# A graph network on one Trainium2 core: node rows and first weights loaded during the sort, and the last layer's bias added by VectorE

**Profiler page.** One profiled execution on the slowest core, in us unless ns is written; L12 is line 12 of the kernel. 1 busy time (PEld: TensorE's weight loads), 2 busy tenths in 40 slices (PEclk: granted clock), 3 DMA queues, 4 the chain that ended last, 5 costly groups with the idle time before them and its releaser, 6 DMA issues. The chain is left out here.

```text
span 5387.3 us, 76314 instructions
## 1 busy us (share of the span) xinstructions
PE 3301.4 (61%) x19122; PEld 2655.8 (49%) x19122; DVE 3119.9 (58%) x10921; ACT 2268.9 (42%) x6075; POOL 3455.6 (64%) x3528
## 2 busy tenths in 40 slices
PE   4877447777567774566636666466664777744445
PEld 4777425555345443454525555455543556533334
DVE  7766548888567776455554555444465666623334
ACT  5222148878334443344424444344434787700000
POOL 0777747775277772777637776577736777247773
PEclk9878768888778887555655555555555666655655
DMA  6333255444244442333323333333323444212222
GB/s 247 109 104 106 76 121 128 125 123 101 77 126 126 123 116 51 78 78 82 59 60 77 77 77 55 83 80 79 77 32 122 138 128 129 43 43 53 53 53 36
DMA packets 296429, 492.04 MB, mean 91 GB/s; under 512 B 118151, under 2 KB 202070, under 8 KB 290759
## 3 DMA queue, kind: packets, MB, share of 16 engines
q0 software_dynamic: 125952, 291.63, 22.5%
q1 hardware_dynamic: 170055, 195.53, 11.4%
HBM read 398.14 MB, written 88.83 MB: 90 GB/s over the span
## 5 line engine op out<-in xcount | busy, mean ns | idle before, releaser
L1006 PE MATMUL bank<-ring,O 128*128 128x264 f32 (+2 forms) x4400 | 1309.5, 452 | 393.7 <-DVE acc L904 365.8
L904 DVE TENSOR_TENSOR acc<-acc,bank 128x264 f32 (+2 forms) x2200 | 754.8, 343 | 1047.5 <-PE bank L1006 830.3
L1006 PEld LDWEIGHTS bank<-ring,O 128*128 128x128 f32 x4400 | 953.3, 276 | 670.3 <-DVE acc L904 520.7
L1052 ACT ACTIVATE Otmp<-iota_f,meta 128x128 bf16<-128x128 f32 x2200 | 694.3, 387 | 0.0
L845 POOL DMA_INDIRECT ring<-table_l0b,meta x440 | 452.8, 1029 | 257.7 <-issue 126.4
L890 DVE TENSOR_TENSOR ring<-ring 128x256 f32<-128x256 f32 (+1 forms) x1100 | 566.8, 524 | 67.8 <-ACT ring L1079 63.6
L1371 POOL DMA_INDIRECT ring<-table_l,meta x440 | 415.8, 945 | 276.8 <-ACTq L1360 143.0
L845 POOL DMA_INDIRECT ring<-table_l1a,meta x440 | 437.0, 993 | 226.5 <-issue 126.8
L845 POOL DMA_INDIRECT ring<-table_l0a,meta x440 | 450.6, 1024 | 189.8 <-issue 122.5
L268 POOL DMA_INDIRECT sorted_edges<-rec,dest x416 | 406.6, 978 | 254.1 <-DVE dest L353 128.0
L1172 POOL DMA_INDIRECT ring<-table_l,meta x440 | 420.5, 956 | 231.8 <-issue 133.8
(11 more groups left out here) (351 smaller groups left out, 6983.1 us busy)
## 6 DMA issues: line engine op xcount, KB each, us to landing
ODT<-dst_onehots SPq DMA_DIRECT2D x105, 640.0 KB
sorted_edges<-padt SPq DMA_DIRECT2D x20, 1452.0 KB, 30.7
ring<-sorted_edges SPq DMA_DIRECT2D x21, 1320.0 KB, 6.0
evr<-in_edge_attr SPq DMA_DIRECT2D x51, 512.0 KB
ring<-table_l,meta POOLq DMA_INDIRECT x880
dst_onehots<-ODT SPq DMA_DIRECT2D x21, 640.0 KB, 3.9
ring<-table_l0a,meta POOLq DMA_INDIRECT x440
ring<-table_l0b,meta POOLq DMA_INDIRECT x440
```

Of the source, the lines that this page charges most:

```text
L904: v.tensor_tensor(a, a, psS[t % 3][:, 0:WS], ALU.add).then_inc(ac_done.h, 1)
L1006: pe.matmul(psS[t % 3][:, 0:WS], O[gq % 3][:, i % 4, :], ring[:, slot(c, i), 0:WS], start=True, stop=True).then_inc(sg_done.h, 1)
L1052: ins = a.activation(tmp[:, i, :], iota_f[:, :], ACT.Abs, scale=-1.0, bias=e_ld[:, t + i:t + i + 1])
```

**Starting point.**

| what | us |
|---|---|
| median of 3 runs | 5392.41 (5387.24 to 5393.45) |
| the profiled execution's own time, and its span | 5389.1, 5387.3 |
| busy: TensorE matmul, VectorE, ScalarE, GpSimd | 3301.4, 3119.9, 2268.9, 3455.6 |
| mean granted TensorE clock | 0.671 |
| stretch 400 to 450 of the sort: TensorE, VectorE, ScalarE, GpSimd busy | 36.79, 32.75, 11.61, 38.12 |
| message stage | about 4677 to 4762 |
| result stage | about 5327 to 5387 |
| a VectorE add of 264 elements from a bank (L904), mean | 0.343 |

**Task.**

```python
x = _layernorm(x + _L0_gnn_ref(...))   # three GAT layers, heads x channels 4x64, 4x64, 1x128
x = _layernorm(x + _L1_gnn_ref(...))   # two GAT layers, 4x32
x = _layernorm(x + _L2_gnn_ref(...))   # edge attention with edge vectors and weights
x = _layernorm(x + _L3_gnn_ref(...))
# first layer of L0, and all of L3:
h = (x @ W).reshape(N, H, C); al_s = (h * a_src).sum(-1); al_d = (h * a_dst).sum(-1)
messages = relu(node_features[src] @ W1.T + b1)
agg = segment_sum(messages, tgt)
return relu((agg + node_features) @ W2.T + b2)
```

**Modification.**

- The counts of the sort share their memory with buffers of later stages, the node rows among them. As soon as the last starts are scanned, VectorE clears the last node block, and the sync engine loads the node rows and the first weights between two loads of edge vectors. VectorE prepares the weights at column 266 of the 416. The separate blocks that cleared and loaded the node rows are gone, and the first table begins with TensorE's turns. The class GatWeights is moved up unchanged.
- In the message and the result stage the bias lies in all 128 rows, one matmul a block is left, and VectorE adds the bias from the bank (one instruction for four blocks, one for the fifth). In the message stage ScalarE applies Relu afterwards in `Z`, one step later; in the result stage VectorE applies it as the max of the instruction that adds the residual.

```diff
--- before.py
+++ after.py
@@ -118,6 +118,74 @@
         def loaded(eng):
             eng.wait_ge(s_load, count["load"])
 
+        early = sb("early", [P, NB * EC // 2])
+        taken = [0]
+
+        def share_early(*shape):
+
+            n = math.prod(shape)
+            part = early[:, taken[0]:taken[0] + n]
+            taken[0] += n
+            assert taken[0] <= NB * EC // 2
+            names = "abc"[:len(shape)]
+            return part.rearrange(f"p ({' '.join(names)}) -> p {' '.join(names)}", **dict(zip(names, shape)))
+        X, small, wrow, own_z = share_early(NB, D), share_early(4, NB * 4), share_early(256), share_early(NB, 4)
+        adE = [share_early(3, RM) for i in range(2)]
+        asE, ld4 = share_early(RM), share_early(RM)
+        zT, fT, mlT = (share_early(P)[0:RM, :] for i in range(3))
+
+        s_prep = sem("next_weights_loaded")
+        prep_count = [0]
+
+        def loads_before(following):
+
+            if following:
...
+
+        W0a = GatWeights("l0a", D, T["L0_gnn_W0"], T["L0_gnn_as0"], T["L0_gnn_ad0"], T["L0_gnn_b0"], 64, 4, -1.0)
+
         rec_d = nc.dram_tensor("sorted_edges", [P * NT, RW_REC], f32).ap()
         rec_v = rec_d.rearrange("(p t) f -> p t f", p=P)
 
@@ -137,7 +205,7 @@
                 dest = sb2("dest", [P, EC], u32)
                 kb_b, ld_b = sb2("kb_b", [P, EC], bf16), sb2("ld_b", [P, EC], bf16)
                 OHI = sb2("OHI", [P, EC, NB], bf16)
-                CNT = sb2("CNT", [P, NB, EC], bf16)
+                CNT = early[:, :].bitcast(bf16).rearrange("p (b c) -> p b c", c=EC)
                 START = sb2("START", [P, NB, EC + 1])
                 bid = sb2("bid", [P, NB])
                 tot = sb2("tot", [P, NB])
@@ -160,6 +228,8 @@
 
                 s_in, s_const, s_padded, s_pool = sem("s_in"), sem("s_const"), sem("s_padded"), sem("s_pool")
                 s_pads = sem("pad_tile_ready")
+                s_clear, s_x = sem("counts_free"), sem("node_rows_loaded")
+                first_weights = loads_before(W0a)
                 s_ident, s_flt, s_turn, s_turned = (sem(n) for n in ("ident_ready", "inputs_as_float", "inputs_transposed", "inputs_stored"))
                 s_wt = sem("edge_weight_loaded")
                 s_hi = sem("high_onehot")
@@ -203,6 +273,12 @@
                         ev = T["edge_attr_128"]
                         sp.wait_ge(s_zero, 1)
                         for g in range(EC // 8):
+                            if g == 20:
+                                x = T["x"]
+                                sp.wait_ge(s_clear, 1)
+                                sp.dma_start(X[:, 0:NB - 1, :], x[0:(NB - 1) * P, :].rearrange("(b p) c -> p b c", p=P)).then_inc(s_x, 16)
+                                sp.dma_start(X[0:LASTN, NB - 1, :], x[(NB - 1) * P:N, :]).then_inc(s_x, 16)
+                                W0a.load(sp)
                             if g >= 3:
                                 sp.wait_ge(s_evt, 2 * (g - 3) + 2)
                             slot = g % 3
@@ -211,6 +287,7 @@
                                          ev[8 * g * P:(8 * g + n) * P, :].rearrange("(c p) f -> p c f", p=P)).then_inc(s_ev[slot], 16)
                             if n < 8:
                                 sp.dma_start(evr[slot][0:EREST, n, :], ev[(EC - 1) * P:E, :]).then_inc(s_ev[slot], 16)
+                        sp.wait_ge(s_x, 32)
 
                     @block.gpsimd
                     def _(g):
@@ -363,6 +440,12 @@
                                 v.wait_ge(s_rank, c - 3)
                             v.tensor_scalar(junk[c % 4][:, :], psX[c % 2][:, 0:P], dstf[:, c:c + 1], None, ALU.is_equal, ALU.add,
                                             accum_out=rank[:, c:c + 1]).then_inc(s_rank, 1)
+                            if c == 2 + NB:
+                                v.wait_ge(s_scan, 1 + 2 * NB)
+                                v.memset(X[:, NB - 1, :], 0.0).then_inc(s_clear, 1)
+                            if c == 16 * SB + 10:
+                                v.wait_ge(s_prep, first_weights)
+                                W0a.prepare(v)
                             if c % SB == 2 and c > SB:
                                 place(c // SB - 1)
                         place(NBAT - 1)
@@ -498,7 +581,6 @@
 
         setup()
 
-        X = sb("X", [P, NB, D])
         Z = sb("Z", [P, NB, 264])
         acc = sb("acc", [P, NB, 264])
         ring = sb("ring", [P, 3 * KM, 264])
@@ -519,10 +601,7 @@
         QKlo = Z[:, :, :].bitcast(bf16)[:, :, 0:129]
         xT5 = [carve(GB5, P) for i in range(2)]
         QKp = Z[:, :, :].rearrange("p b c -> p (b c)").bitcast(bf16)[:, 0:NB * 3 * 129].rearrange("p (b q c) -> p b q c", q=3, c=129)
-        small = sb("small", [P, 4, NB * 4])
-        wrow = sb("wrow", [P, 256])
         Vp = sb("Vp", [P, NB, 12], bf16)
-        own_z = sb("own_z", [P, NB, 4])
 
         F = sb("F", [RM, NCH, P + 2], bf16)
         FA = sb("FA", [RM, NCH, P], bf16)
@@ -535,10 +614,7 @@
         O = [sb(f"O{i}", [P, 4, P]) for i in range(3)]
         Otmp = [sb(f"Otmp{i}", [P, 4, P], bf16) for i in range(2)]
         Ob = [sb(f"Ob{i}", [P, 4, P], bf16) for i in range(2)]
-        adE = [sb(f"adE{i}", [P, 3, RM]) for i in range(2)]
-        asE = sb("asE", [P, RM])
-        ld4 = sb("ld4", [P, RM])
-        zT, fT, mlT, m1T, mT, wT, pT, mmT, neT = (sb(n, [RM, P]) for n in ("zT", "fT", "mlT", "m1T", "mT", "wT", "pT", "mmT", "neT"))
+        m1T, mT, wT, pT, mmT, neT = (sb(n, [RM, P]) for n in ("m1T", "mT", "wT", "pT", "mmT", "neT"))
         cdT = sb("cdT", [RM, 2])
         fw = [sb(f"fw{i}", [1, 4 * (KM + 1)]) for i in range(2)]
         bw = sb("bw", [1, 4 * KM + 1])
@@ -1577,28 +1603,21 @@
             return nc.dram_tensor(f"table_{w.name}", [NB * P, w.RW], f32).ap()
 
         def first_table(w):
-            loads_before(w)
             table = table_of(w)
             pr = Projection(X, D, WA, w.cols)
             with nc.Block() as block:
                 @block.sync
                 def _(sp):
-                    w.load(sp)
                     send_table(sp, table, w.RW)
 
                 @block.vector
                 def _(v):
-                    v.wait_ge(s_prep, prep_count[0])
-                    w.prepare(v)
-                    v.nop().then_inc(rows_ready.h, 1)
                     for b in range(NB):
                         pr.store(v, b, bias_row[:, 0:w.cols])
                     split_terms(v, w, True)
 
                 @block.tensor
                 def _(pe):
-                    rows_ready.stage(1)
-                    pe.wait_ge(rows_ready.h, rows_ready.at(0))
                     pr.multiply_all(pe, False)
 
                 @block.scalar
@@ -2044,20 +2063,18 @@
                 if g:
                     pe.wait_ge(self.stored.h, self.stored.at(g - 1))
                 for i in range(GB5):
-                    ins = pe.matmul(self.product(i), self.xT5[:, i, :], self.W, start=True, stop=self.bias is None)
-                    if self.bias is not None:
-                        ins = pe.matmul(self.product(i), ones[0:1, 0:P], self.bias, start=False, stop=True)
+                    ins = pe.matmul(self.product(i), self.xT5[:, i, :], self.W, start=True, stop=True)
                 ins.then_inc(self.made.h, 1)
 
-            def relu(self, a, g, to):
-                a.wait_ge(self.made.h, self.made.at(g))
+            def store(self, v, g, to):
+                v.wait_ge(self.made.h, self.made.at(g))
                 four, one = self.products()
-                a.activation(to[:, g * GB5:g * GB5 + 4, 0:D], four, ACT.Relu)
-                a.activation(to[:, g * GB5 + 4, 0:D], one, ACT.Relu).then_inc(self.stored.h, 1)
+                v.tensor_tensor(to[:, g * GB5:g * GB5 + 4, 0:D], four, bc(self.bias, 1, 4), ALU.add)
+                v.tensor_tensor(to[:, g * GB5 + 4, 0:D], one, self.bias, ALU.add).then_inc(self.stored.h, 1)
 
         first_steps, second_steps = ([sig(f"{n}{i}") for n in ("five_turned", "five_kept", "five_multiplied", "five_stored")]
                                      for i in range(2))
-        s_gelu, s_norm = sig("values_gelu"), sig("rows_normed")
+        s_gelu, s_norm, s_relu = sig("values_gelu"), sig("rows_normed"), sig("messages_ready")
 
         def root_of(a, g):
             x = small[:, 2, part5(g)]
@@ -2077,20 +2094,20 @@
         def message_table():
 
 
-            for x in (rows_ready, s_var, s_root, s_gelu, s_norm):
+            for x in (rows_ready, s_var, s_root, s_gelu, s_norm, s_relu):
                 x.stage(NG5)
             for x in (s_raw, s_tw):
                 x.stage(1)
             table = nc.dram_tensor("table_l3", [NB * P, D], f32).ap()
             values = GroupProjection(Yl, WA[:, 0, 0:D], None, 0, xT5[0], first_steps)
-            messages = GroupProjection(X, turnedW, brow[0:1, 2, 0:D], 4, xT5[1], second_steps)
+            messages = GroupProjection(X, turnedW, brow[:, 2, 0:D], 4, xT5[1], second_steps)
             share = own_z[:, :, 0:1]
 
```

(75 more changed lines are left out.)

**Predicted.** Each change was priced by what ends its wait, with VectorE pacing the message and last stages afterwards: 19.5 + 25 + 14 = 58 us less, hence 5334 us, range 5318 to 5352, with 0.95 for faster.

**Outcome.** The edit saved 1.1% of the run time.

The changed kernel takes 5332.61 us (median, 5327.86 to 5337.7) against 5392.18 us beside it: ratio 0.9892, 95% interval 0.988 to 0.9905, so some 58 us (51 to 65) or 1.1% faster; the two medians themselves lie 59.6 us apart. The profiled execution has a span of 5331.7 us against 5387.3, which is 55.6 us less, at a mean granted clock of 0.660 against 0.671.

What follows compares the result with a forecast made beforehand.

Steps and rivals of the forecast that it cites:

- Behind the sort: Between sort and first TensorE turn: loads and weight preparation done during the counts let TensorE start just behind the barrier, 19.5 us less.
- The preparation in the sort: In the sort: seven VectorE instructions, under 3 us, move into a stretch paced by GpSimd's issues; charged nothing.
- In the message stage: Message stage: no bias matmuls, Relu no longer blocks ScalarE, VectorE paces at 9 us a step at most; 25 us less.
- In the result stage: Last stage: VectorE paces; first group 4.6 us earlier, last one 14 us earlier, counted as 14 us less.
- the spacing of the groups: Last stage: groups about 7.7 us apart, 6.9 for the last two, instead of 9.4.
- The bias add: VectorE's new add in message and last stage: estimated at 1.0 us from 343 ns for 264 elements.
- The way to the other side: Elsewhere in the kernel: lower granted clock and slower scatter issues cost 75 us, giving 5409 us; slower had 0.02.
- The three forecast terms: Wait behind the sort 19.5 us, message stage 25 us, last stage 14 us; the prediction gave 58 us as their sum.

**Why the prediction was right: three separate waits, each priced by its own rows.**

The main cause of the 58 us is TensorE's time for the bias of the last layer: the two stages that apply it took 144.8 us before and 105.1 after, some 40 us less. Most of that time was lost because one-row bias matmuls alternated with full ones; with full rows in both, and as many matmuls, the two stages took 109.2 us. The rest of the gain is the wait for the node rows and the first weights behind the sort, some 19 us. With only the bias moved to VectorE the kernel took 5357.78 us against 5393.53 (ratio 0.9926, 40 us, 31 to 49); with only the loads during the sort it took 5378.68 (ratio 0.9968, 17 us, 11 to 24).

- **Behind the sort, 19.5 us were forecast.** The forecast said that the first turn of the node rows waited only for the clearing, the node load and the weight preparation. From the last scatter issue to that turn the kernel before took 25.1 us and four variants with its loads 24.0 to 24.9; every kernel with the early loads took 5.3. The step holds.
- **The preparation in the sort was charged with nothing.** GpSimd's scatter issues pace the sort, and the last one stood at 672.6 to 673.7 us in three kernels with early loads and at 673.0 to 675.4 in the five without. The step holds: no cost can be seen.
- **In the message stage 25 us were forecast, 24.5 came.** The forecast put it down to the bias matmuls and to the Relu that held ScalarE back, with VectorE as the pace afterwards, at 9 us a step at most. VectorE's steps took 7.8 us at most, without idle time from 4675.2 to 4711.7; at the two ends of the stage it still waited for TensorE. TensorE's products with one-row bias matmuls took 7.2 us a group, without them 2.5. Taking the matmuls out alone shortened the stage from 84.8 to 62.7 us; moving the Relu alone to 81.6. But with VectorE's add there, the later step was worth 13.0 us (73.3 us with add and Relu in the step of the products, 60.3 one step later). So the forecast was right to count both, and the matmuls are the larger cause.
- **In the result stage 14 us were forecast, 15.3 came.** VectorE became the pace, as said. The 14 is not what its own steps give: 4.6 us for the first group, and four intervals of 7.7, 7.7, 6.9 and 6.9 us in place of 9.4 each, add up to 13.0. So part of the agreement is luck. The term that was mis-sized is the spacing of the groups, 29.2 us in all, where the residual adds stand 6.4, 7.4, 6.7 and 6.7 us apart, 27.1 in all. The first interval holds no scaling of an earlier group, which the sum had charged to it.
- **The bias add was estimated at 1.0 us a group** and took 0.69 and 0.28.
- **The way to the other side**, a lower granted clock and slower scatters that cost 75 us, did not come. The mean granted clock was 0.660 to 0.668 in four executions of the changed kernel and 0.655 to 0.665 in nine later ones of the kernel before. Between the first turn and the message stage the changed kernel's trace is 7.1 us longer than that of the kernel before, though, and no term of the forecast stood for this stretch. Over all traces this stretch took 3984.3, 3988.0 and 3990.7 us with the early loads and 3976.4 to 3988.9 in five without them, so the ranges overlap. Whether some 5 us are given back there stays open.

The three forecast terms add up to 58.5 us, and the same three on the two traces to 59.6. The stretches that the forecast left out took back 4.0 us in these traces, so that the total fits to within a few us, which is no better than the spread of the runs.

The forecast took the time of a group's products, about 7.2 us, from the rows and did not ask why five more matmuls cost 4.7 us when five products cost 2.5. In the kernel before, with only the one row of ones replaced by the identity over 128 rows against the bias in all rows, the same number of matmuls took 4.3 us a group (five pairs at 0.85 us) at a granted clock of 0.50. Both stages fell from 84.8 and 60.0 to 65.6 and 43.6 us, with a higher granted clock in both, and the kernel took 5356.6 us against 5398.49 in one execution of each. So most of the gain, 35.6 of 39.8 us, can be had without fewer matmuls and without VectorE: what cost the time was one-row matmuls alternating with full ones. An estimate with 5.0 us a group at the old clock had put the two stages at 74 and 49 us, which would be 21.8 of the 35.6 us. How much is the spacing and how much the higher clock was not taken apart by a run, and why a one-row matmul opens the gap stays open.

The Trainium skill, page "TensorE: Matmul & The Clock Gate", section "Why this matters for your kernels", says that a single matmul over 32 rows takes the same time as one over 128. The records of one matmul agree: in a pair of the kernel before, the one-row matmul and the full one both last 0.79 us. But where the two alternate, a pair takes 1.45 us against 0.85 with full rows in both at the same clock, and for such a stream the measurement decides.

**What to carry to other kernels.**

A bias added by a one-row matmul between full ones is not a small matmul: price it by the spacing of the pairs in the timeline, and try the identity against a bias held in all rows, or an add by an engine with idle time. When the add moves to the engine that paces the stage, put it one step behind the products: here that step was worth 13.0 us. Loads that stand in blocks of their own behind a long stage can be moved into it once a buffer is free early enough: here 18.7 to 19.8 us of wait went, and no cost showed in the sort.

**What the runs showed of the hardware.**

- Weights of one row between weights of 128: each weight load stood 0.23 us behind the end of the one ahead, which no engine released, and a pair took 1.45 us. With 128 rows in both there is no such gap: 0.85 us at the same granted clock of 0.50. The records show TensorE and its weight load both busy 4.61 of 5 us there, so loads and matmuls overlap. The gaps were seen only where the two row counts alternate; one-row matmuls by themselves were not measured.
- The TensorE that was busy for the larger share had the lower clock. In the message stage of the kernel before (first stretch) TensorE was busy 45.1 of 56 us and had 0.50, the 1.2 GHz level; with full rows (second stretch) it was busy 22.7 of 37 us and had 0.77, a mean over times at that level and at 2.4 GHz. Each line gives the stretch, then the busy time of each engine and how many records it holds.

```profile
core 0: us, PE busy (x) PEld busy (x) DVE busy (x) ACT busy (x) POOL busy (x), PEclk, DMA share, GB/s
4703.00:4759.00 56.00, 45.12 (x135) 31.82 (x135) 20.05 (x42) 16.32 (x33) 0.00 (x0) 0.50 0.08 24
```

```profile
4705.00:4742.00 37.00, 22.66 (x135) 21.12 (x135) 21.24 (x45) 17.06 (x35) 0.00 (x0) 0.77 0.12 36
```

  The Trainium skill, page "TensorE: Matmul & The Clock Gate", section "What's actually happening", puts it so: "the default state is throttled, and activity releases the throttle." The busy share in the records does not follow it here, but that share is itself raised by the lower clock and by the gaps: both stretches hold the same 135 matmul records, and those with full rows stand closer together. So this case does not contradict the sentence; it shows that the busy share alone does not tell the clock. Which property of the one-row matmuls withholds the clock was not measured.
